# Set-up of a 16-head attention layer: side chains moved to later key groups, masked key copies moved from VectorE to GpSimd

**Profile.** The page is one execution under the profiler, slowest core; times in us unless marked ns, Lnnn a source line. Parts: engine busy times, 40 slices in busy tenths (PEclk is TensorE's granted clock), DMA queues, the critical chain, the costliest instruction groups (busy, mean ns, idle before and its releaser), DMA issues. The chain is left out here.

```text
span 1310.4 us, 23118 instructions
## 1 busy us (share of the span) xinstructions
PE 1156.0 (88%) x8740; PEld 766.0 (58%) x8744; DVE 994.3 (76%) x1868; ACT 860.6 (66%) x1303; POOL 315.7 (24%) x351
## 2 busy tenths in 40 slices
PE   7999999848775887799899999888997999999987
PEld 3677767635221444476566676645883666666644
DVE  6788878296748884393889899765986998898654
ACT  5777778475434888332777777555885777777563
POOL 3000000100343000000162745501660365274200
PEclk8899999959977999889999999998998999999999
DMA  6999989201365000821699999524645999999600
GB/s 274 172 187 191 187 167 190 75 1 73 81 116 109 3 2 2 174 94 59 124 207 172 209 184 168 111 85 153 183 132 122 168 179 189 177 170 172 121 1 9
DMA packets 450833, 170.00 MB, mean 130 GB/s; under 512 B 437160, under 2 KB 437544, under 8 KB 449064
## 3 DMA queue, kind: packets, MB, share of 16 engines
q1 hardware_dynamic: 450736, 168.72, 62.1%
HBM read 58.84 MB, written 0.26 MB: 45 GB/s over the span
## 5 line engine op out<-in xcount | busy, mean ns | idle before, releaser
L462 PE MATMUL ps<-ctxT,L_xattn_qk 128*128 128x512 f16 x1152 | 268.9, 383 | 0.8 <-DVE L_xattn_mx L742 0.5
L766 DVE SCALAR_TENSOR_TENSOR arena<-L_xattn_sm,L_xattn_rr,arena 128x1024 f16<-128x1024 f32 x192 | 260.1, 1395 | 9.4 <-ACT arena L612 9.4
L597 ACT ACTIVATE L_xattn_sm<-L_xattn_sm,L_xattn_mx 128x2048 f32<-128x2048 f32 x96 | 192.3, 2003 | 75.1 <-DVE L_xattn_mx L742 73.6
L612 ACT ACTIVATE arena<-L_xattn_sm,L_xattn_rr 128x1024 f16<-128x1024 f32 x192 | 210.0, 1140 | 5.2
L462 PEld LDWEIGHTS ps<-ctxT,L_xattn_qk 128*128 128x128 f16 x1152 | 112.3, 99 | 129.0 <-issue 8.3
L484 PE MATMUL ps<-arena,ctx 128*128 128x256 f16 x1488 | 177.6, 273 | 0.0
L484 PEld LDWEIGHTS ps<-arena,ctx 128*128 128x128 f16 x1488 | 145.5, 98 | 31.8
L742 DVE CUSTOM_DVE_ANT_0 L_xattn_sm<-ps,L_xattn_bias 128x1024 f32<-128x1024 f32 x96 | 117.1, 1219 | 56.1 <-issue 56.0
L742 DVE CUSTOM_DVE_ANT_0 L_xattn_sm<-ps,L_xattn_bias,L_xattn_mx 128x1024 f32<-128x1024 f32 x96 | 123.2, 1284 | 1.4 <-DVE L_xattn_mx L742 1.1
L475 PE MATMUL ps<-arena,ctx 128*128 128x128 f16 x1488 | 100.8, 222 | 10.4 <-DMA arena<-arena 10.4
L475 PEld LDWEIGHTS ps<-arena,ctx 128*128 128x128 f16 x1488 | 92.3, 99 | 26.0 <-DMA arena<-arena 14.3
(11 more groups left out here) (584 smaller groups left out, 2095.3 us busy)
## 6 DMA issues: line engine op xcount, KB each, us to landing
L_ffn_ring<-in_L_ffn_experts SPq DMA_DIRECT2D x34, 384.0 KB, 3.6
arena<-in_L_xattn_w SPq DMA_DIRECT2D x36, 320.0 KB, 3.7
arena<-in_L_ffn_experts SPq DMA_DIRECT2D x8, 768.0 KB, 8.5
arena<-in_L_xattn_w SPq DMA_DIRECT2D x6, 640.0 KB, 7.7
arena<-arena SPq DMA_TRANSPOSE x193, 4.5
arena<-in_L_ffn_codes SPq DMA_DIRECT2D x1, 3072.0 KB, 10.8
arena<-in_L_attn_w SPq DMA_DIRECT2D x1, 2163.0 KB, 19.7
arena<-in_L_attn_w SPq DMA_DIRECT2D x2, 1026.0 KB, 5.0
```

The source lines that it names most:

```text
L462: last = nc.tensor.matmul(ps[:, at, :], qk[:, h // 2, qp, h % 2, b * P:(b + 1) * P], k.ctxT[:, cp, b, at * 512:(at + 1) * 512], start=(a = ...
L597: nc.scalar.activation(sm[:, u % 2, :], sm[:, u % 2, :], ACT.Exp, bias=mx[:, u % 2, 1:2], scale=-1.0, accum_out=rs[:, u % 2:u % 2 + 1]).th ...
L612: nc.scalar.mul(pp[:, u % 2, 0, at], sm[:, u % 2, at], rr[:, u % 2:u % 2 + 1]).then_inc(s.p_high, 1)
L766: nc.vector.scalar_tensor_tensor(pp[:, u % 2, 1, at], sm[:, u % 2, at], rr[:, u % 2:u % 2 + 1], pp[:, u % 2, 0, at], ALU.mult, ALU.subtrac ...
```

**Timings so far.**

- median of 3 runs: 1312.87 us (1312.29 to 1313.31)
- profiled execution: 1312.07 us, span 1310.4 us, mean granted clock 0.954
- TensorE / VectorE / ScalarE / GpSimd busy over the span: 88% / 76% / 66% / 24%
- `variance` of groups 0 to 5 starts at: 335.60, 341.22, 345.25, 350.48, 355.93, 358.89 us
- `variance` of groups 6 to 10 starts at: 361.79, 370.41, 378.16, 384.30, 387.90 us
- `variance` of groups 11 to 15 starts at: 393.24, 397.54, 401.46, 405.60, 409.52 us

**Computes.**

```python
def _ln(t, w, b):
    m = jnp.mean(t, axis=-1, keepdims=True)
    v = jnp.var(t, axis=-1, keepdims=True)
    return (t - m) * jax.lax.rsqrt(v + EPS) * w + b

def _attn(q, k, v):
    s = jnp.einsum('bhqd,bhkd->bhqk', q, k) * SCALE
    p = jax.nn.softmax(s, axis=-1)
    return jnp.einsum('bhqk,bhkd->bhqd', p, v)
b, s1, _ = x.shape
y_dca = y[:, -DCA:, :]
y_main = y[:, :-DCA, :]
kv_dca = (y_dca @ Wkv_dca + bkv_dca).reshape(b, DCA, 2, H, HD)
k_dca = _ln(kv_dca[:, :, 0], kn_dca_w, kn_dca_b)
v_dca = kv_dca[:, :, 1]
s2 = y_main.shape[1]
q = _ln((x @ Wq + bq).reshape(b, s1, H, HD), qn_w, qn_b)
kv = jnp.concatenate([y_main @ Wk + bk, y_main @ Wv + bv], axis=-1)
kv = kv.reshape(b, s2, H, 2 * HD)
k = _ln(kv[..., :HD], kn_w, kn_b)
v = kv[..., HD:]
qT = q.transpose(0, 2, 1, 3)
ctx = _attn(qT, k.transpose(0, 2, 1, 3), v.transpose(0, 2, 1, 3))
ctx = ctx.transpose(0, 2, 1, 3).reshape(b, s1, QDIM)
ctx_dca = _attn(qT, k_dca.transpose(0, 2, 1, 3), v_dca.transpose(0, 2, 1, 3))
ctx_dca = ctx_dca.transpose(0, 2, 1, 3).reshape(b, s1, QDIM)
ctx = ctx + DCA_WEIGHT * ctx_dca
return ctx @ Wo + bo
```

**Patch.** Most side steps of the query chain and of the last keys' chain move to a group one to three numbers later, on the engine that does them; the DMA that turns the query follows group 8 instead of group 7. The four masked copies of the last keys (`kdm`) are made by GpSimd after group 9 instead of by VectorE in group 8. In group 4 of VectorE the last keys' step stands alone, and the sum of the query's squares moves to group 5. Before group 11 TensorE has two more waits. Further moves with no other edit: GpSimd's query products from groups 4 and 5 to 5 and 6, its split from 6 to 7; ScalarE's steps of groups 2, 3, 4, 6, 7, 8 to 4, 5, 6, 8, 9, 10; TensorE's projection of the query from 1 to 2.

```diff
                         sp.dma_start_transpose(
...
-                    if gi == 7:
+                    if gi == 8:
                         sp.wait_ge(s.q_stacked, 1)
                         sp.wait_ge(s.aux_ready, 2)
...
+                    if gi == 9:
+                        pool.wait_ge(s.dT_ready, 1)
+                        for b in range(B):
+                            for c in range(DC):
+                                last = nc.gpsimd.tensor_tensor(kdm[:, DC * b + c, :, :],
+                                                               kdT[:, c, b:b + 1, :].broadcast_to([P, 8, LAST]),
+                                                               per_head(k.hm[:, 0:8]), ALU.mult)
+                        last.then_inc(s.dm_ready, 1)
...
                     if gi == EARLY:
+                        pe.wait_ge(s.qT_ready, 1)
+                        pe.wait_ge(s.dT_ready, 1)
                         pe.wait_ge(s.q_turned, 16)
...
-                    if gi == 6:
+                    if gi == 8:
                         pe.wait_ge(s.dn_ready, 1)
...
-                    if gi == 7:
+                    if gi == 9:
                         pe.wait_ge(s.q1_ready, 1)
...
-                    if gi == 9:
+                    if gi == 11:
                         pe.wait_ge(s.dm_ready, 1)
                         pe.wait_ge(s.qT_ready, 1)
                         pe.wait_ge(s.vb_ready, 1)
...
-                    elif gi == 2:
+                    elif gi == 3:
                         dve.wait_ge(s.q_psum, 1)
...
-                    elif gi == 3:
-                        dve.wait_ge(s.q_squared, 1)
-                        nc.vector.tensor_reduce(var, qsq, AX_X, ALU.add).then_inc(s.qvar, 1)
+                    elif gi == 4:
                         dve.wait_ge(s.d_psum, 1)
...
-                    elif gi == 4:
+                    elif gi == 5:
+                        dve.wait_ge(s.q_squared, 1)
+                        nc.vector.tensor_reduce(var, qsq, AX_X, ALU.add).then_inc(s.qvar, 1)
+                    elif gi == 6:
                         dve.wait_ge(s.qstd, 1)
...
-                    elif gi == 5:
+                    elif gi == 7:
                         dve.wait_ge(s.dstd, 1)
...
-                    elif gi == 6:
+                    elif gi == 8:
                         dve.wait_ge(s.q2_ready, 2)
...
-                    elif gi == 7:
+                    elif gi == 10:
                         dve.wait_ge(s.vrep_psum, 1)
...
-                    elif gi == 8:
-                        dve.wait_ge(s.dT_ready, 1)
-                        for b in range(B):
-                            for c in range(DC):
-                                last = nc.vector.tensor_tensor(kdm[:, DC * b + c, :, :],
-                                                               kdT[:, c, b:b + 1, :].broadcast_to([P, 8, LAST]),
-                                                               per_head(k.hm[:, 0:8]), ALU.mult)
-                        last.then_inc(s.dm_ready, 1)
-                    elif gi == 10:
+                    elif gi == 13:
                         dve.wait_ge(s.ds_psum, 1)
```

More of the change, by code:

```diff
@@ L2302, in _ @@
                                             high, ALU.subtract).then_inc(s.k_low, 1)
-                    if gi == 4:
+                    if gi == 5:
                         pool.wait_ge(s.qn_ready, 1)
@@ L2306, in _ @@
                         nc.gpsimd.tensor_tensor(qr, qr, row_of(qnb), ALU.add).then_inc(s.q1_ready, 1)
-                    if gi == 5:
+                    if gi == 6:
                         pool.wait_ge(s.q1_ready, 1)
@@ L2312, in _ @@
                             .then_inc(s.q2_ready, 1)
-                    if gi == 6:
+                    if gi == 7:
                         pool.wait_ge(s.q_high, 1)
@@ L2437, in _ @@
                         keep_busy(k, 6, 3)
-                    if gi == 1:
+                    if gi == 2:
                         pe.wait_ge(g.xnT_ready, k.xt + 1)
@@ L2576, in _ @@
                         xT_scalar(k, act, k.xnT, 4)
-                    if gi == 2:
+                    if gi == 4:
                         act.wait_ge(s.q_centred, 1)
@@ L2580, in _ @@
                             .then_inc(s.q_squared, 1)
-                    if gi == 3:
+                    if gi == 5:
                         act.wait_ge(s.qvar, 1)
@@ L2599, in _ @@
                                              bias=cols[:, 1:2], scale=cols[:, 0:1]).then_inc(s.dT_ready, 1)
-                    if gi == 8:
+                    if gi == 10:
                         act.wait_ge(s.qT_psum, 1)
```

**Estimate beforehand.** The fourth layer's set-up loop was taken as stopped by late side results on VectorE. First scores 15 us earlier, less 1.4 and about 1.5 us given back, left 12 us: 1301 us, range 1296 to 1308.

**Effect.** New time over old: 0.9952, so close to no change.

| | before | after |
|---|---|---|
| median of 14 runs | 1313.57 us (1311.26 to 1320.38) | 1309.06 us (1302.28 to 1311.46) |
| ratio, 95% interval | | 0.9952 [0.9936, 0.9969] |
| span of the profiled execution, mean granted clock | 1310.4 us, 0.954 | 1307.8 us, 0.948 |
| start of group 0 to the first scores | 59.7 us | 51.7 us |
| start of group 0 to the layer's last addition | 193.0 us | 187.0 us |

The kernel became faster by 0.48%, 6.3 us of 1312.87 (1306.6 us by the ratio), half of the 12 us that were forecast. The ratio compares the means of the runs; the medians in the table differ by 4.5 us. In the trace the changed layer is 6.0 us shorter, which fits the ratio. The two spans differ by less than that mainly because the last layer, which the change doesn't touch, had a lower clock in this one execution (0.80 to 0.86 in three of six windows of 10 us, 1.00 in all six before).

A forecast was written before the change was run, and what follows sets the result against it.

The forecast's parts named there:

- the 12 us that were forecast: Whole kernel: first scores 15 us earlier, less 1.4 and about 1.5 us given back; the remaining 12 us reach the end.
- the late side results hold up the loop: Fourth layer's set-up loop: VectorE's waits of 5.75, 5.23, 3.60 and 2.26 us, together 16.8, stop the whole loop.
- group 8 still waits some 3 us for GpSimd: Set-up group 8: some 3 us of waiting remain for GpSimd's two query products; period estimated at 6.0 us.
- the slow clock was allowed 1.5 us together with GpSimd's queue: Given back after the change: about 1.5 us for a slower clock or GpSimd's queue.
- little of the slow stretch would be left: Behind the long stop six matmuls took 2.74 us, not 1.46; afterwards about 1.5 us allowed for slower clock or GpSimd's queue.
- TensorE would be held by the turned query at group 11: Group 11 starts near 378, first scores near 380; contrary case: gate holds until near 390, 1314 us; slower had chance 0.04.
- the last keys' maxima cost 1.4 us in group 13: Maxima and subtraction, 0.69 us each, move to group 13, where VectorE is the limit: 1.4 us given back.
- The masked copies on GpSimd: Four masked copies, 0.9 us, go from VectorE to GpSimd; counted as little work removed.

**Why the prediction was right in direction and twice too large.**

**The outcome and its main cause.** The kernel became 6.3 us faster because the long stop of groups 6 and 7 in the set-up loop is gone: these two groups took 16.4 us before and 6.2 after, 10.2 us less, as the side results that they waited for are asked for one to three groups later. In the traces of all five kernels that have the later requests these two groups take 6.0 to 6.2 us, and in both that lack them 14 or more; no run put these requests back alone. Groups 2 and 3 gave 4.6 us more in the trace. Of these 14.8 us, groups 4 and 5 cost 0.9 and groups 8 to 10 took back 5.3 us (15.1 to 20.4), because a shorter form of the same stop now stands in group 8 and the slow clock behind it. The first scores came 8.0 us earlier, counted from group 0, and 6.0 us were left at the end of the layer.

**That the late side results hold up the loop: right, but the waits were not independent.** The forecast read four waits of VectorE for results of other engines, 16.8 us in all, as time lost to the whole loop. Two are gone, the wait for GpSimd is 3.32 us instead of 5.75, and the wait behind ScalarE grew, from 3.60 to 5.23 us. Part of the sum was the slow clock's: with 26 more dummy products through the 6.18 us of idle in the kernel before, and nothing else changed, the wait for the replicated values was 2.54 us instead of 5.23, and that behind ScalarE 2.73 instead of 3.60.

**That group 8 still waits some 3 us for GpSimd: right in the wait, short in the period.** It waited 3.32 us, but the group took 7.36 us against the 6.0 estimated. Of the difference, 1.2 us are two small steps of VectorE behind the wait, the cast and the subtraction that split the summed products: they took 1.14 and 0.58 us instead of 0.24 and 0.30 before, with GpSimd at work beside them. With VectorE's sum of GpSimd's query products moved one group later still, the kernel took 0.9912 of the time before instead of 0.9952, 5.3 us less, and groups 8 to 10 took 11.9 us instead of 20.4.

**The step that failed: the slow clock was allowed 1.5 us together with GpSimd's queue, and cost 5.5 us of the loop.** The periods of groups 9 and 10 were estimated at 3.5 and 4.5 us, from durations at full speed. But the forecast itself left a wait of some 3 us in group 8, and behind it TensorE stood idle for 5.23 us, nearly as long as the 6.18 us before; the granted clock was 0.50 again in the next 10 us. Groups 9 and 10 took 5.06 and 8.01 us. With that idle filled by 22 more dummy products, and the wait left as it was, they took 3.29 and 4.30 us, and the kernel 0.9927 of the time before. So 5.5 of the 6.6 us by which groups 2 to 10 exceeded the estimate (39.5 against 32.9) are the slow clock's; of the kernel's time, that filling gave 3.3 us, a rough size, as the intervals of the two ratios overlap. The Trainium skill ("TensorE: Matmul & The Clock Gate", Part 1) says that an idle TensorE falls to its lower clock; the traces agree, at 0.50 behind idle times of 3.62 to 6.18 us, and in some places behind shorter ones, of 1.27 to 1.59 us.

**That little of the slow stretch would be left: wrong.** Filling the idle of group 6 in the kernel before with dummy products gave 3.7 us. With the idle filled in both kernels, the change is worth 0.45% (0.9972 against 0.9927), 5.9 us; as it stands, 6.3. So, as far as these intervals can tell, the slow stretch costs about the same in both kernels; it only lies later.

**That TensorE would be held by the turned query at group 11: right in place, not yet the limit.** In the changed kernel the first scores followed the products at once. With group 8's wait removed (the sum one group later still) the gate held them for 3.62 us, and the clock fell behind it: groups 11 and 12 then took 13.4 us instead of 8.7. That is where part of that run's gain went.

**That the last keys' maxima cost 1.4 us in group 13: about half.** Group 13 took 4.76 us instead of 4.14. What else the layer gave back between group 15 and its end, some 1.2 us, was not followed.

**The masked copies on GpSimd: no effect seen in the time.** With them back on VectorE the kernel took 0.9953 of the time before. **The later start of the query chain: none seen either.** With that start back in groups 1 and 2, it took 0.9950, though groups 2 and 3 took 7.7 us instead of 6.1. Either could hide some 3 us, the width of the intervals.

**What to carry to other kernels.**

Moving a consumer later pays for the stop that it removes, less the stop that takes its place: follow each result to the new place, and where a wait of some microseconds is left there, price the matmuls behind it at the lower clock. Dummy matmuls through the idle, with the wait left in, separate the price of the wait from that of the clock; here the clock was 3.7 us of the kernel's time before the change and about 3.3 after. When the longest wait is gone, look at once for the next gate (here the DMA that turns the query), since the clock falls there too.

**What the runs showed of the hardware.**

The idle that brought the clock down was not the same each time, and neither was the slow stretch behind it: 0.50 behind 3.62 us of idle in one run, for some 10 us, and behind 4.39 us in another, for 3.4 us; behind 5.23 us of idle in the changed kernel it lasted some 17 us, and with the masks on VectorE, behind the same idle, some 10. Nor does the length of the last idle alone tell: in the kernel before with its longest idle filled, six products behind only 1.27 us of idle took 2.74 us, and in the kernel before six behind 1.91 us took 1.47.

VectorE's subtraction in the centring of the query took 1.59 us before and 0.69 after, at the same size. With the start of the query chain put back it took 1.59 us again (VectorE's timeline):

```profile
346.65 1.59 DVE L2744 TENSOR_TENSOR L_xattn_ks<-L_xattn_ks,L_xattn_qst 128x512 f32<-128x512 f32 x1
```

In the kernel before, GpSimd's subtraction of the keys' high parts had begun 0.11 us ahead of it (at 347.42 against 347.53 us). In the kernel after, VectorE began first, at 347.64, and GpSimd's copy, at 347.79, took 1.01 us instead of its usual 0.61 (GpSimd's timeline):

```profile
344.82 0.61 POOL L2300 COPY L_xattn_p<-L_xattn_p 128x512 f16<-128x512 f16 x1 [2.07 <-ACT L_xattn_p L2568]
...
347.79 1.01 POOL L2300 COPY L_xattn_p<-L_xattn_p 128x512 f16<-128x512 f16 x1 [1.24 <-ACT L_xattn_p L2568]
```

So whichever came second was the longer one. The Trainium skill ("SBUF — State Buffer", Who interferes with whom) says that an instruction of VectorE with two inputs in SBUF contends with GpSimd's reads, and that the later one waits; these times agree.

With the stop gone, the DMA that turns the keys shows in the loop: ScalarE waited for it before writing the next high parts in six groups after, 4.2 us in all, in one before, 0.8 us. In the waits of the kernel before (first line) and after, 336 to 400 us (waiting instruction, released by, us in total, times, longest):

```profile
ACT L_xattn_p L2557 <- DMA arena<-L_xattn_p: 0.8, 1, 0.8
ACT L_xattn_p L2568 <- DMA arena<-L_xattn_p: 4.2, 6, 1.1
```
